# Product keys: one outer product for two tokens, with block-diagonal rows that two transfers fill

**Profile.** How to read it: one execution, slowest core, us unless ns; L and a number is a source line. 1 busy time by engine, 2 the same in 40 slices (tenths; PEclk the granted TensorE clock), 3 DMA queues, 4 the chain that set the end, 5 groups by cost and what they waited for, 6 DMA issues and landing times. The chain is left out here.

```text
span 1350.8 us, 26037 instructions
## 1 busy us (share of the span) xinstructions
PE 1093.2 (81%) x8921; PEld 733.4 (54%) x8921; DVE 1062.6 (79%) x3667; ACT 633.5 (47%) x1048; POOL 522.2 (39%) x459
## 2 busy tenths in 40 slices
PE   6579995788887998554999999866766549999997
PEld 2246762233334775212888888812222238888887
DVE  5649996766717996867999999369999699999991
ACT  4356775144455776434333444165555333444330
POOL 2238995000004996220222322118899212322221
PEclk9789997589998999866676776688899767767776
DMA  8000004313100000000000000000000000000001
GB/s 197 1 0 1 0 1 116 74 25 49 26 2 1 1 1 0 0 0 1 2 2 2 3 2 2 1 0 1 0 0 0 0 1 2 2 2 2 2 3 32
DMA packets 29364, 18.91 MB, mean 14 GB/s; under 512 B 2859, under 2 KB 28220, under 8 KB 29244
## 3 DMA queue, kind: packets, MB, share of 16 engines
q1 hardware_dynamic: 26072, 14.74, 5.2%
q10 hardware_dynamic: 3172, 2.62, 0.7%
HBM read 12.96 MB, written 4.19 MB: 13 GB/s over the span
## 5 line engine op out<-in xcount | busy, mean ns | idle before, releaser
L1741 PE MATMUL psum<-rows,onehot 64*64 64x32 f16 x4096 | 261.9, 296 | 24.3 <-DVE onehot L2060 24.3
L1741 PEld LDWEIGHTS psum<-rows,onehot 64*64 64x64 f16 x4096 | 259.8, 219 | 27.7 <-DVE onehot L2060 27.6
L600 POOL TENSOR_TENSOR hl<-h,hcut 128x512 fp32r<-128x512 f32 x128 | 183.7, 1469 | 46.4 <-DVE hcut L130 46.4
L1923 POOL TENSOR_TENSOR WG<-WG,G 128x1024 f32<-128x1024 f32 x32 | 75.7, 2364 | 224.7 <-DVE WG L2072 224.7
L1433 POOL TENSOR_TENSOR Bu<-Bs,dtu 128x512 f32<-128x512 f32 x64 | 130.2, 2059 | 12.4 <-ACT Bs L1542 11.2
L1847 ACT ACTIVATE high_part_of<-psum 128x512 f32<-128x512 f32 x64 | 38.3, 598 | 187.2 <-PE psum L1741 187.0
L992 ACT ACTIVATE P<-psum 128x1024 f32<-128x1024 f32 x64 | 65.5, 1024 | 101.5 <-PE psum L1039 101.5
L130 DVE TENSOR_SCALAR hcut<-h 128x512 uint32<-128x512 uint32 x128 | 110.0, 899 | 0.0
L680 ACT ACTIVATE h<-psum,smallT 128x512 f32<-128x512 f32 x128 | 85.2, 688 | 38.5 <-PE psum L138 38.4
L1144 DVE TENSOR_REDUCE m<-psum 128x2 f32<-128x512 f32 x128 | 81.1, 683 | 24.2 <-PE psum L1018 21.8
L1598 DVE TENSOR_TENSOR_SCAN h<-Ab,Bu 128x512 f32<-128x512 f32 x64 | 96.6, 1509 | 3.5 <-POOL Bu L1433 2.5
(11 more groups left out here) (297 smaller groups left out, 2277.8 us busy)
## 6 DMA issues: line engine op xcount, KB each, us to landing
slots<-attention_parts SPq DMA_DIRECT2D x32, 96.0 KB
attention_parts<-parts ACTq DMA_DIRECT2D x18, 128.0 KB, 3.6
slots<-attention_parts SPq DMA_DIRECT2D x32, 64.0 KB
xin<-in_L_attn_a_x_dram SPq DMA_DIRECT2D x4, 256.0 KB, 4.3
w<-in_L_ffn_w_dram SPq DMA_DIRECT2D x1, 1024.0 KB, 5.3
key_out<-in_L_ffn_key_out_dram SPq DMA_DIRECT2D x2, 512.0 KB
slots<-attention_parts SPq DMA_DIRECT2D x32, 32.0 KB
out_dram<-xout SPq DMA_DIRECT2D x4, 256.0 KB, 2.5
```

Source lines behind the costliest of these rows:

```text
L600: e.tensor_tensor(hl[:, x % 4, s, :], h[:, x % 4, s, :], hcut[:, x % 4, s, :], ALU.subtract).then_inc(low_ready, 1)
L1741: mm = e.matmul(k.psum[half, O0 + n // 16, (n % 16) * 2 * HI:(n % 16 + 1) * 2 * HI], onehot[half, a, :, n], rows[half, :, :, a * OW + n], ...
L1923: e.tensor_tensor(WG[:, :, half], WG[:, :, half], G[:, p % 2, :, half], ALU.mult).then_inc(wg_ready, 1)
```

**Timings so far.**

| | before |
|---|---|
| median time of three runs | 1353.88 us |
| the profiled execution: its time, its span | 1352.63 us, 1350.8 us |
| TensorE busy (weight loads beside it) | 1093.2 us, 81% (733.4 us, 54%) |
| VectorE busy | 1062.6 us, 79% |
| ScalarE, GpSimd busy | 633.5 us (47%), 522.2 us (39%) |
| matmuls of `outer`, both layers | 4096, busy 261.9 us |
| the two builds of `onehot`, both layers | 32, busy 71.9 us |

**Reference program.**

```python
    def _L1_ffn_ref(inputs, gamma, beta, w_q, keys, key_in, key_out):
        ...
        s, i = jax.lax.top_k(sim, k)
        ...
        scores, pk = jax.lax.top_k(all_scores, k)
        idx = jnp.take_along_axis(all_idx, pk, axis=-1)
        w_down = key_in[idx]
        w_up = key_out[idx]
        o = jnp.einsum('bnd,bnhkd->bnhk', inputs, w_down)
        o = jax.nn.gelu(o, approximate=False) * jax.nn.softmax(scores, axis=-1)
        return jnp.einsum('bnhk,bnhkd->bnd', o, w_up)
```

**Modification.** Each round, two transfers of the SyncE queue copy `rows` into a new tile `paired`, 512 KB each by its shape (64 partitions of 8 KB): the upper half of the partitions goes to one block of columns, the lower half to another. The other two blocks are set to zero once in each layer by GpSimd. One product of 128 contracted rows, 64 columns of weights and 64 moving columns then makes the outer products of two tokens, so a round has 128 in place of 256. Their order alternates between the upper and the lower 64 partitions of PSUM. `outer` waits for the transfers (`pairs_ready`), and the build of the next `rows` waits for them too, no longer for the outer products. The pairing puts other tokens beside each other, so columns of `zT` and `xT` are read and written in runs of 16 (`tokens_of`), and ScalarE's copy and the join read PSUM in that order. On TensorE `sim(p + 2)` moves between the two halves of `outer`, and on ScalarE `sims_out(p + 2)` moves ahead of the third copy.

```diff
--- before.py
+++ after.py
@@ -1657,6 +1657,8 @@
         shareT = sb("shareT", [128, 2, 128], F16)
         at_high = sb("at_high", [128, HI, 128], F16)
         rows = sb("rows", [128, 2, HI, 128], F16)
+        paired = sb("paired", [128, 2, 2, HI, 128], F16)
+        cleared, pairs_ready = sem("cleared"), sem("pairs_ready")
         high_part_of = sb("high_part_of", [128, 2, HI, QW])
         onehot = sb("onehot", [128, 2, LOW, OW], F16)
         G, WG = sb("G", [128, 2, HI, 128]), sb("WG", [128, HI, 128])
@@ -1691,6 +1693,10 @@
 
             return slice(p * PW, (p + 1) * PW)
 
+        def tokens_of(t, p, half):
+
+            return t[:, pair(p)].rearrange("p (r q h i) -> p h q r i", r=2, q=QUARTERS, h=2)[:, half]
+
         with nc.Block() as block:
             @block.tensor
             def _(e):
@@ -1713,7 +1719,7 @@
                             for r in range(2):
                                 mm = e.matmul(k.bank[A0 + t % 2][r * LOW:(r + 1) * LOW, j * 128:(j + 1) * 128],
                                               k.key_inT[:, (4 * t + j) * LOW:(4 * t + j + 1) * LOW],
-                                              k.zT[:, p * PW + r * 128:p * PW + (r + 1) * 128], start=True, stop=True)
+                                              tokens_of(k.zT, p, r), start=True, stop=True)
                         mm.then_inc(a_mm, 1)
 
                 def turn(p):
@@ -1730,16 +1736,16 @@
                 def outer(p, a):
 
                     wait(e, oh_ready, 2 * p + a + 1)
-                    wait(e, rows_ready, p + 1)
+                    wait(e, pairs_ready, 32 * (p + 1))
                     for q in range(2):
                         done = QUARTERS * p + 2 * a + q
                         wait(e, joined, done - 1)
-                        for i in range(QW):
-                            n = q * QW + i
-                            for r in range(2):
-                                half = slice(r * LOW, (r + 1) * LOW)
-                                mm = e.matmul(k.psum[half, O0 + n // 16, (n % 16) * 2 * HI:(n % 16 + 1) * 2 * HI], onehot[half, a, :, n],
-                                              rows[half, :, :, a * OW + n], start=True, stop=True)
+                        for i in range(16):
+                            for h in range(2):
+                                n = q * QW + h * 16 + i
+                                mm = e.matmul(k.psum[h * LOW:(h + 1) * LOW, O0 + 2 * q + i // 8, i % 8 * 4 * HI:(i % 8 + 1) * 4 * HI],
+                                              onehot[:, a, :, n], paired[:, :, :, :, a * OW + n].rearrange("p r s j -> p (r s j)"),
+                                              start=True, stop=True)
                         mm.then_inc(outer_mm, 1)
 
                 def out(p):
@@ -1748,7 +1754,7 @@
                         wait(e, low_share, p + 2)
                     for r in range(2):
                         e.matmul(k.bank[TB if r == 0 else XB][:, 384:512], k.ident[:, :],
-                                 k.xT[:, p * PW + r * 128:p * PW + (r + 1) * 128], start=True, stop=False)
+                                 tokens_of(k.xT, p, r), start=True, stop=False)
                     wait(e, wg_ready, 2 * p + 2)
                     for j in range(HI):
                         for r in range(2):
@@ -1764,9 +1770,9 @@
                 turn(0)
                 for p in range(PAIRS):
                     outer(p, 0)
-                    outer(p, 1)
                     if not last(p, 2):
                         sim(p + 2)
+                    outer(p, 1)
                     if not last(p):
                         activations(p + 1, (0, 1))
                         turn(p + 1)
@@ -1793,7 +1799,8 @@
 
                     wait(e, out_mm, p + 1)
                     for r, b in enumerate((TB, XB)):
-                        i = e.activation(k.xT[:, p * PW + r * 128:p * PW + (r + 1) * 128], k.bank[b][:, 384:512], ACT.Copy)
+                        i = e.activation(tokens_of(k.xT, p, r),
+                                         k.bank[b][:, 384:512].rearrange("p (q r i) -> p q r i", q=QUARTERS, r=2), ACT.Copy)
                     i.then_inc(x_done, 1)
 
                 def sims_out(p):
@@ -1844,8 +1851,8 @@
                     n = QUARTERS * p + 2 * a + q
                     wait(e, outer_mm, n + 1)
                     wait(e, joined, n - 1)
-                    e.activation(high_part_of[:, q, :, :],
-                                 k.psum[:, O0 + 2 * q:O0 + 2 * q + 2, :].rearrange("p b (n s j) -> p s j (b n)", s=2, j=HI)[:, 0],
+                    e.activation(high_part_of[:, q, :, :].rearrange("p j (r n) -> p j r n", r=2),
+                                 k.psum[:, O0 + 2 * q:O0 + 2 * q + 2, :].rearrange("p b (n r s j) -> p s j r (b n)", r=2, s=2, j=HI)[:, 0],
                                  ACT.Copy).then_inc(high_out, 1)
 
                 e.wait_ge(bn, 5)
@@ -1866,13 +1873,13 @@
                     high_out_of(p, 0, 1)
                     if not last(p):
                         numbers(p + 1)
+                    if not last(p, 2):
+                        sims_out(p + 2)
                     high_out_of(p, 1, 0)
                     if not last(p):
                         positions(p + 1)
                         exponentials(p + 1)
                     high_out_of(p, 1, 1)
-                    if not last(p, 2):
-                        sims_out(p + 2)
                     if not last(p, 3):
                         normalise(p + 3)
                     if not last(p):
@@ -1882,10 +1889,24 @@
                         gelus(p + 1, (2, 3))
                     new_x(p)
 
+            @block.sync
+            def _(e):
+                e.wait_ge(cleared, 2)
+                for p in range(PAIRS):
+                    wait(e, rows_ready, p + 1)
+                    wait(e, outer_mm, QUARTERS * p)
+                    for r in range(2):
+                        half = slice(r * LOW, (r + 1) * LOW)
+                        e.dma_start(paired[half, r, :, :, :], rows[half, :, :, :]).then_inc(pairs_ready, 16)
+
             @block.gpsimd
             def _(e):
                 e.memset(bn_eps[:, :], BN_EPS).then_inc(eps_set, 1)
                 e.wait_ge(eps_set, 1)
+                e.memset(paired[0:LOW, 1, :, :, :], 0.0).then_inc(cleared, 1)
+                e.wait_ge(cleared, 1)
+                e.memset(paired[LOW:128, 0, :, :, :], 0.0).then_inc(cleared, 1)
+                e.wait_ge(cleared, 2)
                 e.tensor_copy(number[:, :, :], along(k.iota_f[:, 0:CAND], 128)).then_inc(numbers_made, 1)
                 e.wait_ge(numbers_made, 1)
 
@@ -2051,7 +2072,7 @@
                     e.tensor_tensor(at_high[:, :, :], number[:, 0:HI, :], across(highT[:, :], HI), ALU.is_equal).then_inc(at_ready, 1)
                     wait(e, at_ready, p + 1)
                     wait(e, low_share, p + 1)
-                    wait(e, outer_mm, QUARTERS * p)
+                    wait(e, pairs_ready, 32 * p)
                     e.tensor_tensor(rows[:, :, :, :], at_high[:, :, :].unsqueeze(1).broadcast_to([128, 2, HI, 128]),
                                     across(shareT[:, :, :], HI), ALU.mult).then_inc(rows_ready, 1)
 
@@ -2069,9 +2090,9 @@
                     if a == 0 and q == 0:
                         wait(e, out_mm, p)
                     wait(e, high_out, QUARTERS * p + 2 * a + q + 1)
-                    e.tensor_tensor(weights(a)[:, :, q * QW:(q + 1) * QW],
-                                    k.psum[:, O0 + 2 * q:O0 + 2 * q + 2, :].rearrange("p b (n s j) -> p s j (b n)", s=2, j=HI)[:, 1],
-                                    high_part_of[:, q, :, :], ALU.add).then_inc(joined, 1)
+                    e.tensor_tensor(weights(a)[:, :, q * QW:(q + 1) * QW].rearrange("p j (r n) -> p j r n", r=2),
+                                    k.psum[:, O0 + 2 * q:O0 + 2 * q + 2, :].rearrange("p b (n r s j) -> p s j r (b n)", r=2, s=2, j=HI)[:, 1],
+                                    high_part_of[:, q, :, :].rearrange("p j (r n) -> p j r n", r=2), ALU.add).then_inc(joined, 1)
 
                 top_keys(0, 0)
                 top_keys(0, 1)
```

**Estimate beforehand.** VectorE was taken to bound steady rounds, where gain and stall cancel. Last rounds save 10 us over two layers, less 2 to 4 us for zeroing and colder TensorE: about 1353.9 - 7 = 1347 us, range 1335 to 1374 us.

**Outcome.** The kernel now needs 1.5% more time.

The changed kernel took 1373.66 us, the median of four runs (1372.27 to 1376.26), against 1353.27 us for the kernel before beside it (1348.5 to 1356.36). The ratio is 1.0154, with a 95% interval of 1.0133 to 1.0176: it is slower by 20.4 us. The profiled execution has a span of 1370.5 us, 19.7 us more than before.

The account below looks back on a forecast made before the run.

Parts of the forecast that it names:

- VectorE sets the round: Steady round of 29.3 us: VectorE is busy 28.08 us and waits only about 1.2 us.
- a round's halved outer products lie off the path: Steady rounds: outer products fall from 16.35 to about 8.2 us behind VectorE's searches, giving 0.2 us a round.
- 5 to 6 us from `rows` to the first product: Each round: estimated wait for 1 MB of transfers, from a 1024 KB load of 5.3 us; stall 0 to 0.7 us.
- a quarter of products at 2.05 us: Before the first join: a quarter of a round's new outer products needs 2.05 us, at 62 to 64 ns each.
- stall and gain cancel: Steady rounds: a transfer stall of 0.2 us in the middle cancels VectorE's gain of 0.2 us a round.
- 5 us saved in each last round: Each layer's last round: start moves from 2.3 to 5.5 us after `rows`, work shrinks 8.2 us; 10 us for two layers.
- 2 to 4 us for zeroing and colder TensorE: Whole kernel: 2 to 4 us given back for zeroing and for colder TensorE stretches after the new pause.
- The way to slower that the forecast named: Transfers land after 7.5 us: 14 rounds stall 2.2 us each, last rounds give 6 us, near 1378 us; slower overall 0.33.
- The room: Between `rows` and the first join, 8.2 us later: transfers landing within 5.3 us cost nothing.

**Why the prediction was wrong.**

**The main cause.** The change is slower because the two transfers that fill the block-diagonal tile stand between the build of `rows` and the first product. They take 7.0 us there, and with the first quarter of products and ScalarE's copy behind them the first join can start 10.2 us after `rows`, where VectorE has other work for 8.2 us. With the transfers made in the first round of a layer alone (later rounds then multiply with its rows) and everything else as changed, the kernel took 1334.65 us in place of 1373.66; with a quarter of their bytes it took 1338.92 us. With the order of TensorE and ScalarE put back and the transfers kept it took 1372.92 us, a round then taking 31.3 us in place of 31.7.

**Right: VectorE sets the round.** The forecast held that a round's halved outer products lie off the path. VectorE's busy time stayed (1062.6 to 1061.6 us) while TensorE lost 100.5 us. Even with the transfers gone after a layer's first round, a round took 29.3 us against 29.7: over six rounds VectorE waited 0.7 us for the outer products in place of 2.7, and 5.1 us for GpSimd's `cand_key` in place of 2.8.

**The step that failed: 5 to 6 us from `rows` to the first product.** It was taken over from one load from HBM of 1024 KB that landed after 5.3 us, with shorter lines than the transfers have. The trace shows 7.0 us. The second transfer is issued some 0.55 us behind the first (two issues take 1.10 us), and one of 512 KB lands after 4.5 to 6.5 us, 5.6 in the middle. Longer lines brought no higher rate. From 1243 to 1247 us, with the DMA engines 0.99 busy, the pair moved 217 GB/s. The loads at the start of the kernel before, the one of 1024 KB among them, moved 358 GB/s from 11.9 to 15.3 us. The two sizes give about the same rate: a quarter of the bytes landed after 2.3 us, so 768 KB more in the pair took 3.3 us more, about 240 GB/s, an estimate from the two medians. Which difference from that load makes the lower rate (a copy from SBUF to SBUF, 64 partitions in each transfer, the length of the lines) no run here shows.

The Trainium skill (DMA: Bandwidth & Descriptors, "Anatomy of one DMA — SWDGE (gpsimd) path") gives a fit of 2.0 us and bytes over 436 GB/s for a transfer issued by GpSimd. An estimate by it for a transfer of 128 KB is 2.3 us, as these landed here; for both large ones as one it is 4.4 us, where the trace has 7.0 us from `rows` to the product. These were issued by SyncE, and the 217 GB/s at 0.99 busy are not the fit's rate. The measurement decides.

**Mis-sized: a quarter of products at 2.05 us.** The forecast took 62 to 64 ns for a product, from another one with 128 contracted rows. A quarter's 32 products took 2.3 us, 73 ns each (4.65 us for 64). With the copy behind it, the first join was ready 10.2 us after `rows`, where the forecast had 8.4 and VectorE had work for 8.2. That is the wait of 1.96 us. The third join waited 0.46 and 0.85 us in two rounds, against 0.54 in the old kernel; with the order of TensorE and ScalarE put back it did not wait. A round grew by 2.1 us, and 12 of them by 25.4 us, where the forecast let stall and gain cancel.

**Mis-sized: 5 us saved in each last round.** It was 2.4 us. The start came some 1.5 us later than assumed (7.0 for 5.5 us after `rows`) and the products took 9.1 us in place of 8.2. Without the transfers the same stretch gave 7.1 us a layer (36.4 to 29.3), so the idea was sound there and most of it went into the transfers.

**Mis-sized: 2 to 4 us for zeroing and colder TensorE.** From a layer's first `rows` to its first product of GpSimd it was 0.65 us more. Zeroing took GpSimd 7.0 us in the last layer, and it then waited 11.9 us for VectorE before its next work on the searches. The mean granted clock of TensorE was 0.824 after and 0.805 before, so it was not colder on the whole.

**The way to slower that the forecast named happened.** It said that transfers of over 7.5 us would stall 14 rounds by 2.2 us each and end near 1378 us. Measured were 7.0 us, 2.1 us a round and 1373.66 us. That the stall came so near is partly chance: the transfers ended 0.5 us sooner than this way assumed, and the quarter and its copy took 3.2 us in place of 2.9. The room was known, as 8.2 us less those 2.9 us left 5.3 us for 1 MB. What was missing was the price of a transfer of this kind, and the load that stood in for it was too cheap.

**What to carry to other kernels.**

Before halving an engine's work, find what sets the round: here most of TensorE's 100 us were off the path, and all that the change put on it was the way from `rows` to the first product. Price a transfer between two steps as a fixed part and its bytes at a rate measured on a transfer of the same kind, as the rate of the loads was too high here (358 for 217 GB/s). Add the issue of each further transfer, and compare the sum with the other work that the waiting engine has; the room was 5.3 us and the need 7.0. Fewer bytes helped: a quarter of them turned 20 us of loss into some 14 us of gain, in a kernel that left three quarters of the later rows stale. An earlier start of the transfers was not tried.

**What was unexpected.**

A product of `outer` costs the same at either level of TensorE's clock. Two windows of the changed kernel (us, TensorE busy, granted clock, DMA share, GB/s), one at half speed and one at full:

```profile
1248.50:1253.00 4.50, 4.50 (x64) 0.50 0.02 4
1255.60:1260.00 4.40, 4.40 (x65) 1.00 0.00 2
```

The 64 products in each took 4.65 and 4.69 us, 73 ns for 64 moving columns at 1.2 GHz and at 2.4 GHz. The old products with half the rows and half the columns took 64 ns, so two tokens in one product save 43% (73 ns for 127.7) and not half. The Trainium skill (TensorE: Matmul & The Clock Gate, "Wait — 56ns, not 53.3ns?") tells of a floor of about 62 ns for each matmul in one mode of decoding, which binds once the array's own work is shorter. That the time does not follow the clock agrees with a floor of that kind; the 73 ns are more than its size, and no run here shows what makes them.
